# Rounding by bit peeling in a transformer block: both lanes of the u peel on ScalarE Sign, and the q1 peel in two's complement on VectorE

## The edit

In the u peel the odd lane is now treated as the even one: ACT writes its Sign, DVE updates it with one STT, lane after lane, and both lanes are cast with the bias -0.5. The semaphore counts follow: 20 DVE instructions a pair instead of 28, 18 on ACT instead of 10. In stage P the two ACT passes (Sign and Abs) and the sign product are gone; DVE peels the signed value itself in 8 steps with shifted thresholds, an STT subtracts the remainder, and ACT casts the result to q1 with a bias of -128. The first comparison of a half waits for the cast of the half before, since both use the tile `paby`.

```diff
--- before.py
+++ after.py
@@ -572,6 +572,7 @@
 
     pA_v, pA_a, pA_m = sV.n, sA.n, sMM.n
     prev_q1ts = None
+    prev_pcast = None
     prev_xadd_end = None
     for ts in range(NTS):
         abase_evac = sA.n
@@ -852,28 +853,35 @@
 
         HW = DC * TS // 2
         for hh in range(2):
-            @SCA
-            def _(sc, hh=hh, tok_y1=tok_y1):
-                sc.wait_ge(sV.h, tok_y1 if hh == 0 else sV.n)
-                sc.activation(out=sgn_p[:], in_=hbuf[:, hh * HW:(hh + 1) * HW],
-                              func=AF.Sign)
-                sc.activation(out=paby[:], in_=hbuf[:, hh * HW:(hh + 1) * HW],
-                                     func=AF.Abs)
-            tok_absgn = sA.n
-
             @VEC
-            def _(v, ts=ts, hh=hh, tok_absgn=tok_absgn, tok_ln1sp=tok_ln1sp):
-                v.wait_ge(sA.h, tok_absgn)
+            def _(v, ts=ts, hh=hh, tok_ln1sp=tok_ln1sp, pcast=prev_pcast):
                 if hh == 0:
                     v.wait_ge(sLn1.h, tok_ln1sp)
-                emit_peel(v, paby[:], res1[:, 0:HW])
-                v.tensor_mul(out=res1[:, 0:HW], in0=paby[:], in1=sgn_p[:])
-                v.tensor_tensor(
+                if pcast is not None:
+                    v.wait_ge(sA.h, pcast)
+                hb = hbuf[:, hh * HW:(hh + 1) * HW]
+                for k in range(8):
+                    v.tensor_scalar(out=paby[:],
+                                    in0=(hb if k == 0 else res1[:, 0:HW]),
+                                    scalar1=float(2.0 ** (7 - k)) - 128.5,
+                                    scalar2=float(2.0 ** (7 - k)),
+                                    op0=ALU.is_ge, op1=ALU.mult)
+                    v.tensor_tensor(out=res1[:, 0:HW],
+                                    in0=(hb if k == 0 else res1[:, 0:HW]),
+                                    in1=paby[:], op=ALU.subtract)
+                v.scalar_tensor_tensor(out=paby[:], in0=res1[:, 0:HW],
+                                       scalar=-1.0, in1=hb,
+                                       op0=ALU.mult, op1=ALU.add)
+            tok_pq = sV.n
+
+            @SCA
+            def _(sc, ts=ts, hh=hh, tok_pq=tok_pq):
+                sc.wait_ge(sV.h, tok_pq)
+                sc.activation(
                     out=q1[:, ts * DC * TS + hh * HW:ts * DC * TS + (hh + 1) * HW],
-                    in0=hbuf[:, hh * HW:(hh + 1) * HW], in1=res1[:, 0:HW],
-                    op=ALU.subtract)
-            tok_q1ts = sV.n
-        prev_q1ts = tok_q1ts
+                    in_=paby[:], func=AF.Copy, bias=-128.0)
+            prev_pcast = sA.n
+        prev_q1ts = tok_pq
 
     tok_q1 = sV.n
     tok_ln1_all = sLn1.n
@@ -1229,7 +1237,7 @@
             return 8 if (mid_cb is not None and p >= NP // 2) else 0
         for u in range(HC // 2):
             pp, lane = divmod(u, 2)
-            vfin[(ts, u)] = vb + 28 * pp + 27 + lane
+            vfin[(ts, u)] = vb + 20 * pp + 19 + lane
         sl = slice(ts * TS, (ts + 1) * TS)
 
         @blk.gpsimd
@@ -1255,8 +1263,6 @@
         def _(v, ts=ts, vb=vb, ab=ab, sl=sl):
             s2bc = s2b.ap()[:, sl].rearrange("p (c w) -> p c w", c=1) \
                                   .broadcast_to((128, 2, TS))
-            E0, E1 = 0, 2 * TS
-            O0, O1 = 2 * TS, 4 * TS
             for p in range(NP):
                 for lane in range(2):
                     u = 2 * p + lane
@@ -1265,26 +1271,20 @@
                              .rearrange("p (c w) -> p c w", c=2)
                     v.tensor_tensor(out=ubv, in0=ubv, in1=s2bc, op=ALU.mult)
                 for k in range(8):
-                    v.wait_ge(sA.h, ab + 10 * p + soff(p) + k + 1)
-                    v.scalar_tensor_tensor(
-                        out=zt2[:, E0:E1],
-                        in0=mq2[:, E0:E1], scalar=HYB_S[k],
-                        in1=(ub2 if k == 0 else zt2)[:, E0:E1],
-                        op0=ALU.mult, op1=ALU.add)
-                    v.tensor_scalar(out=mq2[:, O0:O1],
-                                    in0=(ub2 if k == 0 else zt2)[:, O0:O1],
-                                    scalar1=float(2.0 ** (7 - k)) - 128.5,
-                                    scalar2=-2.0 * HYB_S[k],
-                                    op0=ALU.is_ge, op1=ALU.mult)
-                    v.tensor_tensor(out=zt2[:, O0:O1],
-                                    in0=(ub2 if k == 0 else zt2)[:, O0:O1],
-                                    in1=mq2[:, O0:O1], op=ALU.subtract)
+                    for lane in range(2):
+                        c0, c1 = lane * 2 * TS, (lane + 1) * 2 * TS
+                        v.wait_ge(sA.h, ab + 18 * p + soff(p) + 2 * k + lane + 1)
+                        v.scalar_tensor_tensor(
+                            out=zt2[:, c0:c1],
+                            in0=mq2[:, c0:c1], scalar=HYB_S[k],
+                            in1=(ub2 if k == 0 else zt2)[:, c0:c1],
+                            op0=ALU.mult, op1=ALU.add)
                 for lane in range(2):
                     c0, c1 = lane * 2 * TS, (lane + 1) * 2 * TS
                     v.scalar_tensor_tensor(
                         out=mq2[:, c0:c1], in0=zt2[:, c0:c1], scalar=-1.0,
                         in1=ub2[:, c0:c1], op0=ALU.mult, op1=ALU.add)
-        assert sV.n == vb + 28 * NP
+        assert sV.n == vb + 20 * NP
 
         @SCA
         def _(sc, ts=ts, vb=vb, ab=ab):
@@ -1292,10 +1292,13 @@
                 if mid_cb is not None and p == NP // 2:
                     mid_cb(sc)
                 for k in range(8):
-                    sc.wait_ge(sV.h, vb + 28 * p + (1 if k == 0 else 3 * k))
-                    sc.activation(out=mq2[:, 0:2 * TS],
-                                  in_=(ub2 if k == 0 else zt2)[:, 0:2 * TS],
-                                  func=AF.Sign, bias=pbh[:])
+                    for lane in range(2):
+                        c0, c1 = lane * 2 * TS, (lane + 1) * 2 * TS
+                        sc.wait_ge(sV.h, vb + 20 * p
+                                   + (1 + lane if k == 0 else 2 * k + 1 + lane))
+                        sc.activation(out=mq2[:, c0:c1],
+                                      in_=(ub2 if k == 0 else zt2)[:, c0:c1],
+                                      func=AF.Sign, bias=pbh[:])
                 for lane in range(2):
                     u = 2 * p + lane
                     c0, c1 = lane * 2 * TS, (lane + 1) * 2 * TS
@@ -1305,12 +1308,11 @@
                     if pu is not None:
                         sc.wait_ge(*st_tok[pu])
                     sc.activation(out=q2c[:, lane * 1024:(lane + 1) * 1024],
-                                  in_=mq2[:, c0:c1], func=AF.Copy,
-                                  bias=(-0.5 if lane == 0 else -128.0))
+                                  in_=mq2[:, c0:c1], func=AF.Copy, bias=-0.5)
                     st_tok[(ts, u)] = rQ2S.inc(lane, sc.dma_start(
                         out=q2_sp[ts, u // 2, :, (u % 2) * 1024:(u % 2 + 1) * 1024],
                         in_=q2c[:, lane * 1024:(lane + 1) * 1024]))
-        assert sA.n == ab + 10 * NP + (8 if mid_cb is not None else 0)
+        assert sA.n == ab + 18 * NP + (8 if mid_cb is not None else 0)
 
     prev_next_ok = None
     prev_res2 = None
@@ -1531,7 +1533,7 @@
 
     emit_q2_slice(0)
     for ts in range(NTS):
-        dg1_gate = sA.n + (10 * (NP // 2) + 8 if ts + 1 < NTS else 8)
+        dg1_gate = sA.n + (18 * (NP // 2) + 8 if ts + 1 < NTS else 8)
         f2_m0 = emit_f2_loads_mms(ts, dg1_gate)
         if ts + 1 < NTS:
             emit_q2_slice(ts + 1, mid_cb=mk_evdg0(ts, f2_m0))
```

## The computation

```python
def _act_quant(x):
    scale = QB / jnp.maximum(jnp.max(jnp.abs(x), axis=-1, keepdims=True), EPS)   # QB = 127
    q = jnp.clip(jnp.round(x * scale), -QB - 1, QB) / scale
    return x + jax.lax.stop_gradient(q - x)

def _bitlinear(x, w):
    return jnp.einsum('bsd,od->bso', _act_quant(x), _weight_quant(w))

def _L0_ffn_ref(x, w_norm, w_gv, w_out):
    residual = x
    h = x * jax.lax.rsqrt(jnp.mean(x * x, axis=-1, keepdims=True) + EPS) * w_norm
    gv = _bitlinear(h, w_gv)                 # w_gv (16384, 2048)
    value, gate = jnp.split(gv, 2, axis=-1)
    u = value * jax.nn.silu(gate)
    out = _bitlinear(u, w_out)               # w_out (2048, 8192)
    return residual + out

x = _layernorm(x + _L0_attn_ref(...), axis=-1)
x = _layernorm(x + _L0_ffn_ref(...), axis=-1)
```

## Where the time went without the edit

| | us |
|---|---|
| median of 3 executions | 7857.1 (7849.48 to 7857.51) |
| profiled execution | 7864.1 |
| span of the profiled execution, slowest core | 7862.5 (cores 7803.4 to 7862.5) |
| DVE busy | 4533.8 (58%) |
| PE busy | 3643.7 (46%) |
| ACT busy | 2498.6 (32%) |
| POOL busy | 350.1 (4%) |
| u peel, first to last peel instruction on zt | 4664.0 to 7413.7 |

### One profiled run, no edit

How to read it: one execution, slowest core, us unless ns; L and a number is a source line. 1 busy time by engine, 2 the same in 40 slices (tenths; PEclk the granted TensorE clock), 3 DMA queues, 4 the chain that set the end, 5 groups by cost and what they waited for, 6 DMA issues and landing times.

```text
span 7862.5 us, 48073 instructions; the slowest of 8 cores (7803.4 to 7862.5 us)
## 1 busy us (share of the span) xinstructions
PE 3643.7 (46%) x13138; PEld 1417.4 (18%) x13138; DVE 4533.8 (58%) x3817; ACT 2498.6 (32%) x2458; POOL 350.1 (4%) x663
## 2 busy tenths in 40 slices
PE   2100211202278998898898830005425260706186
PEld 0000000000133333333333310002102120202032
DVE  3845466584744444444444467777775777677612
ACT  3520312213244444444444422222322222222301
POOL 2011000000000000000000000000000000000000
PEclk7555555555688777777777755557656575757577
DMA  8997100101133333333333311113233233415132
GB/s 205 319 335 227 43 21 22 43 3 38 67 125 122 121 121 121 121 121 121 121 121 121 118 43 54 54 64 126 94 116 106 78 124 90 129 51 169 48 123 102
DMA packets 217451, 853.62 MB, mean 109 GB/s; under 512 B 34656, under 2 KB 34656, under 8 KB 159840
## 3 DMA queue, kind: packets, MB, share of 16 engines
q1 hardware_dynamic: 83376, 436.26, 17.0%
q0 software_dynamic: 78512, 313.60, 12.8%
q10 hardware_dynamic: 55296, 100.69, 3.8%
HBM read 694.24 MB, written 167.77 MB: 110 GB/s over the span
## 4 chain that ended last, share of the span: by engine, by line
DVE 51%; ACT 18%; DMA 11%; PE 8%; issue 7%; POOL 2%; ACTq 1%; DVEq 1%; SPq 0%; POOLq 0%
DVE zt L80 16%; DVE mq L80 6%; DMA ub<-u_sp 5%; DVE res L80 3%; DVE paby L80 3%; PE pout L1370 3%; ACT wqt L80 3%; ACT wqs L80 3%; DMA wmean<-wgvt 3%; DVE sg_t L80 2%; DVE u_r L80 2%; DVE gc_t L80 2%; DVE Mx L80 2%; ACT sg_t L80 2%; ACT gc_t L80 2%
## 5 line engine op out<-in xcount | busy, mean ns | idle before, releaser
L1370 PE MATMUL pout<-q_r,qo_r 128*128 128x512 bf16 x4096 | 1051.4, 428 | 1302.6 <-ACT mq L80 649.1
L1090 PE MATMUL pvg<-q,qwv 128*128 128x512 bf16 x4096 | 1174.4, 452 | 460.3 <-DVE u_r L80 301.2
L1095 PE MATMUL pvg<-q,qwg 128*128 128x512 bf16 x4096 | 1072.2, 422 | 0.0
L80 ACT ACTIVATE mq<-zt,pbh 128x1024 f32<-128x1024 f32 x448 | 515.8, 1151 | 1099.9 <-DVE zt L80 1099.9
L1370 PEld LDWEIGHTS pout<-q_r,qo_r 128*128 128x128 bf16 x4096 | 437.3, 107 | 1920.8 <-issue 1806.3
L1090 PEld LDWEIGHTS pvg<-q,qwv 128*128 128x128 bf16 x4096 | 453.8, 112 | 1149.0 <-issue 1049.7
L80 ACT ACT_TABLE_LOAD x81 | 103.9, 1283 | 1698.0 <-DVE q L80 404.3
L80 DVE SCALAR_TENSOR_TENSOR zt<-mq,zt 128x1024 f32<-128x1024 f32 x448 | 549.4, 1226 | 80.7 <-DVE zt L80 80.7
L80 DVE TENSOR_TENSOR zt<-zt,mq 128x1024 f32<-128x1024 f32 x448 | 549.2, 1226 | 48.0 <-DVE mq L80 1.8
L1095 PEld LDWEIGHTS pvg<-q,qwg 128*128 128x128 bf16 x4096 | 434.5, 106 | 593.7 <-issue 473.9
L80 DVE TENSOR_TENSOR ub<-ub,s2b 128x1024 f32<-128x1024 f32 x128 | 156.9, 1226 | 444.1 <-DMA ub<-u_sp 443.2
(11 more groups left out here) (153 smaller groups left out, 4011.9 us busy)
## 6 DMA issues: line engine op xcount, KB each, us to landing
wld<-wgvt SPq DMA_DIRECT2D x128, 1024.0 KB, 5.6
qo_r<-qo_sp SPq DMA_DIRECT2D x128, 1024.0 KB, 5.1
wmean<-wgvt SPq DMA_DIRECT2D x64, 1024.0 KB, 7.5
wmean<-wgvt POOLq DMA_DIRECT2D x64, 1024.0 KB, 11.2
wo_r<-woutT POOLq DMA_DIRECT2D x128, 512.0 KB, 4.8
u_sp<-u_r POOLq DMA_DIRECT2D x64, 1024.0 KB, 4.7
ub<-u_sp POOLq DMA_DIRECT2D x256, 256.0 KB, 5.3
wmean<-woutT SPq DMA_DIRECT2D x64, 512.0 KB, 12.7
```

Of the source, the lines that this page charges most:

```text
L80: r = f(*a, **kw)
L1090: t.matmul(pvg[:, 2 * q * TS:(2 * q + 1) * TS], qwv[:, r * 2048 + k * 128:r * 2048 + (k + 1) * 128], q1[:, (ts * DC + k) * TS:(ts * DC + k ...
L1095: last = t.matmul(pvg[:, (2 * q + 1) * TS:(2 * q + 2) * TS], qwg[:, r * 2048 + k * 128:r * 2048 + (k + 1) * 128], q1[:, (ts * DC + k) * TS ...
L1370: last = t.matmul(pout[:, d * TS:(d + 1) * TS], qo_r[:, base + d * 128:base + (d + 1) * 128], rhs, start=(j == 0), stop=(j == HC - 1))
```

## Expected

The prediction took DVE to bound both peels, with ACT and PE waiting for it. Savings of 374 us in the u peel and 21 us in the q1 peel gave 7857 - 395 = 7462 us, range 7410 to 7560.

## Measured

Change in run time: -4.8%.

| | before | after |
|---|---|---|
| median of 8 executions | 7853.3 us (7825.3 to 7868.2) | 7471.7 us (7440.2 to 7495.1) |
| ratio of after to before | | 0.9518, 95% interval 0.9497 to 0.9539 |
| span of the profiled execution, slowest core | 7862.5 us | 7493.4 us |
| DVE / ACT / PE busy, slowest core | 4533.8 / 2498.6 / 3643.7 us | 4196.1 / 3052.1 / 3380.7 us |

The kernel is 382 us (4.8%) faster. The forecast was 7462 us with a range of 7410 to 7560.

The account below looks back on a forecast made before the run.

Parts of the forecast that it names:

- The limit: u peel and q1 peel: DVE sets the pace with ACT and PE waiting; u step after, DVE 2.80 us, ACT about 2.5.
- the round trip of a lane: u peel after the change: one lane's STT and Sign with gaps take 2.58 us, fitting under DVE's 2.80 us a step.
- The main cause: u peel: odd lane's comparison and subtraction leave DVE for an STT; step 3.53 to 2.80 us, 374 us over 512 steps.
- the wait for the next pair's data: u peel, behind each pair: this wait was claimed to stay as it is, with no saving or loss.
- PE not the new limit: Stretch of 1,024 matmuls: PE costs 239 of 640 us, and the stretch shrinks only to about 550.
- Stage P: Peel of q1, 8 halves: a half falls from 66.3 to 63.7 us, saving 2.6 each, 21 us in all.
- the 8.8 us of wait: Peel of q1 before the change: each half waits 8.8 us for Sign and Abs before its 7 steps.
- The way to the other side: u peel: concurrent Sign stretches STT from 1.23 to 1.65 us, step 3.64, kernel 7892 us; chance of slower 0.03.
- The sum: Whole kernel: u peel 374 plus q1 peel 21 gives 395 us saved, 7857 to 7462 us.

## Looking back

### Why the prediction was right

- **The limit, right.** It said that DVE alone sets the pace of the u peel, before and after. After the change nearly every STT follows the STT before it, 1.40 us apart, and the Signs on ACT fit beside it. With each Sign cut to half its columns (0.72 us instead of 1.15) the u peel took 2364.4 us against 2364.7 and the kernel 7451 us, so ACT and the round trip of a lane were not the limit. With each STT cut to half its columns the u peel fell by 97 us and the kernel took 7349.7 us, so DVE was, with 0.20 us a step to spare before ACT takes over. ACT needs 2.60 us a step there; the forecast had about 2.5.
- **The main cause, right.** The forecast was a step of 2.80 us instead of 3.53, 374 us over 512 steps. The step measured 2.80 us. The u peel went from 2743.6 to 2364.7 us in the median of the cores, 378.9 less, and with the new u peel alone the kernel took 7445 us, ratio 0.950. A comparison (0.69) and a subtraction (1.23) of the odd lane left DVE for one STT (1.23), with one gap less. The remaining 5 us match the wait for the next pair's data, which went from 431.4 to 426.4 us in the median; the forecast left it unchanged, and no run tests that term by itself.
- **Why overlap and not amount.** With both lanes put into one Sign and one STT of 2,048 columns, DVE was busy for 2.29 us a step instead of 2.45, but each engine waited for the other, the step took 4.48 us and the kernel 8319 us. So less work on DVE does not make the gain unless the STT of one lane runs during the Sign of the other.
- **PE not the new limit, right.** The 1,024 matmuls of a slice fit in a 550 us window, as forecast, and PE still waited 521.5 us in four waits for DVE at the ends of the slices.
- **Stage P, mis-sized.** The forecast was 63.7 us a half (8 steps, one STT and 3.6 us for the cast) against 66.3, 21 us in all. The cast is exposed for 5.1 us: a table load of 1.28 us stands ahead of it. The load was in the 8.8 us of wait that the forecast took away, and was not put back. A half costs 60.0 + 5.1 = 65.1 us, 8 x 1.2 = 10 us; the last slice was 2.9 us shorter in the trace (132.96 to 130.04), which makes 12 us for four. With the new stage P alone the kernel took 7816 us against 7846 (ratio 0.9968, 0.9949 to 0.9987), which excludes neither 10 us (ratio 0.9987) nor 21. Among the executions with a mean granted clock of 0.694 or more on every core the difference is 10 us (medians 7811.8 and 7821.8), and over all four slices the traces of two kernels with the new stage P are 4 to 11 us shorter than those of two with the old.
- **The way to the other side, not taken.** If Sign and STT had stretched each other, the kernel would have been slower. The STT took 1226 ns before, with no Sign beside it, and 1226 ns after, with a Sign beside nearly all of it.
- **The sum.** 374 + 10 = 384 us with the corrected term, against 382 measured (interval 362 to 395). The uncorrected 395 us lies at the edge of that interval: the whole time alone would not have shown that the term of stage P was about twice too large. In part two misses cancelled, about 10 us too much there and 5 too little in the u peel.

### What to carry to other kernels

When one engine sets the pace and another waits beside it, price the new step for each engine and for the round trip, with the gaps; the largest of the three is the step, and here that gave 2.80 us, as measured. Splitting the data into two lanes that the engines take in turn is what makes moved work free: with the same work in one larger tile the kernel took 847 us more. Before a pass is moved to another engine, look at what stands ahead of that engine's instruction today: a wait that goes away and one that comes back may hold the same fixed cost.

### What the runs showed of the hardware

In this kernel a load of ACT's table (1.28 us) stands ahead of the first activation of a separate block of its program, even from one copy to the next: on core 1 after, one load starts at 1936.45 ahead of the copy of mu_b and another at 1940.60 ahead of the copy of c1b, with nothing else on ACT between. The traces have 81 loads before and after, and 77 once four pairs of blocks were joined. A block can hold a further one: on core 1 after, ACT goes from Silu to Exp inside one block, with a load at 110.73. It goes from Sign to the copy and back in every pair of the u peel with none. The Trainium skill, "ScalarE: Activation LUTs", section "What ACT_TABLE_LOAD costs", gives about 1283 ns for the load itself; the trace agrees with its mean of 1283 ns. The same section adds a drain of about 1380 ns for every switch to a different set; the trace does not show one. From Silu to Exp the load starts 0.13 us after the Silu has ended (110.60 and 110.73) and the Exp 0.01 us after the load (112.02). At the cast of q1, DVE's whole wait of 5.09 us is the load (1.28), the cast (3.62) and 0.19 us of gaps.

The stretch behind the u peel differs between the cores of one execution by 45 us, more than stage P's whole saving. After the change it took 399 to 407 us on six cores and 445 to 450 on cores 6 and 7. The same 100 us of it on core 5 and on core 7 (length, then busy us of PE, weight load, DVE, ACT, POOL, then the granted clock):

```profile
7150.00:7250.00 100.00, 93.03 (x423) 41.65 (x422) 0.00 (x0) 5.96 (x9) 0.00 (x0) 0.97 0.37 138
```
```profile
7150.00:7250.00 100.00, 99.70 (x380) 41.11 (x378) 0.00 (x0) 0.17 (x1) 0.00 (x0) 0.81 0.35 125
```

Core 5 finishes 423 matmuls although it idles for 7 us; core 7 is busy throughout and finishes 380. Read in windows of 10 us, core 5 has the upper level of 2.4 GHz (1.00) in nine of ten, and 0.66 in the one that follows its pause at 7220 us. Core 7 has 0.81 in all ten, and so has core 6 from 7120 us up to its own pause at 7220: a steady value between the two levels of 2.4 and 1.2 GHz, with 40 matmuls in 10 us where core 5 has 48. Core 4 stays at 1.00 but for its own pause, though cores 4 to 7 share one die of the chip. What decides which cores get less was not tried. With the new u peel alone no core of the profiled execution had the long stretch (401 to 407 us). That kernel's lower median, 7445 us against 7472, is therefore no sign that the new stage P costs time: the one execution of the changed kernel in which every core had a mean clock of 0.704 or more took 7440.2 us, and the three such executions of the other 7436.4 to 7445.3.
